# Attention with a mixture of experts on one core: two values products behind each other at every second step

## The chip, the cores and the metric

The kernel runs on one core of a Trainium2 chip. The metric is the device time of one execution in microseconds. The kernel before was timed in three runs: 875.62, 875.73 and 877.25 us, median 875.73 us. One more execution, the profiled one, is what all rows below come from.

## The reference

Input is x of shape (2, 1024, 128). It is normalised over its last axis, and the result goes into an attention layer and a layer of experts; both outputs are added to x. In the attention there are 16 heads of 64 for each of the 2 batch entries:

```
q = rmsnorm(x @ Wq) ; k = rmsnorm(x @ Wk) ; v = x @ Wv          # per head, 64 wide
gate = softplus(k . u_n / sqrt(D))                               # one number a key
bias = -dist * omega_eff * gate[key]  (causal, -inf above the diagonal)
attn = softmax(q @ k.T / sqrt(D) + bias)
y = attn @ v ; out = y @ Wproj
```

The experts: a router takes 8 of 32 experts for each token, at most 128 tokens an expert; each expert is two matrix products with silu(gate) * up between them, and its output is weighted and added to its tokens. Everything is computed to the accuracy of 32-bit floats.

## The kernel before, in words

The 16 heads times 2 batch entries are taken in 16 pairs of heads (a period each): the first period, 14 in loops and the last one. A period has two slots, a = 0 and a = 1, one for each head of the pair, and a slot has 12 steps. n = 2s + a numbers the heads.

A slot works through the causal part of a 1024 x 1024 score matrix, transposed: keys on partitions, queries along the free axis. `STC` lists its 12 chunks. Chunks 0 to 3 are the first 512 queries against 4 blocks of 128 keys, with widths 512, 384, 256 and 128; chunks 4 to 11 are the other 512 queries against 8 blocks, with widths 512 four times, then 512, 384, 256 and 128. At step i TensorE does, in the order written in `slot`:

- `score_chunk` i into one of two banks of `ST`: two matmuls (L465, L466) and, on a diagonal block, a bf16 matmul that adds the mask (L468). It waits until ScalarE has taken chunk i - 2 from that bank.
- a maximum chunk of the next head (`max_chunk`, L448 and on a diagonal L451) into one of two banks of `SM`, at the six steps i = 1 to 6 in slot 0 and 3 to 8 in slot 1; it waits until VectorE has reduced the chunk two before it (L901). `MAXC` lists these 12 chunks: widths 128, 256, 384, 512, then 512 with 128, 512 with 256, 512 with 384 and 512 with 512. At step i these are the chunks 2(i - first) and, further down, 2(i - first) + 1.
- `values_product` of a chunk (L567), which multiplies the exponentials of the chunk by the values and adds into `AV`. It lags the scores by `LAG` = 3 steps, so that at steps 0 to 2 it is the last three chunks of the slot before. It waits for the exponential of its chunk, at chunk 0 and 4 also until VectorE has taken the output of the slot before (L912).
- the second maximum chunk, and then whatever of the other work is written for that step.

That other work prepares the next pair in slot 0: the key and query projections at steps 1 and 3 (L366 to L368), the sums of squares for the norms at steps 5 and 7 (L395), the gate at step 8 (L401: 16 matmuls of two columns), the transposes of the bias rows at step 11 (L408). Slot 0 also has the output projection at steps 9 and 10 (L503); step 9 of both slots has the transpose of the row maxima (L458). Slot 1 has the experts at steps 2, 4 and 8 (L476, L485, L492) and the values of the next pair at steps 9 and 10. All of it shares two banks, `XB`, which are used in turn; each use waits until the use before of the same bank has been read. The gate uses the bank of the first query norm.

ScalarE, VectorE, GpSimd and SyncE each run their own program in the same steps, in an order written out by hand, and meet TensorE by semaphores. ScalarE at step i first takes scores i (L776, exponentials into one of four buffers of `PR`; it waits for the product of chunk i - 4, which read that buffer), then what its step adds: at steps 6 and 8 of slot 0 two logarithms and an exponential for the norms (L665, L667), at step 9 the row maxima (L698) and three small activations of the gate (L671 to L675), at step 11 two copies of bias rows (L681). VectorE reduces maxima, multiplies the norms in (L858, L863), makes the bias from the gate (L825 to L842) and normalises the outputs. GpSimd forms the low parts of queries and keys (L1131) and moves the experts' tokens. `slot` of TensorE, which the change touches, is called twice by `period`, and `period` once for each pair; behind the last period the products that are still open are issued by a loop of their own.

Of the kernel before, what the change touches and what calls it, by code (L numbers as in the profile page):

```python
# [57 lines left out]
NC = len(STC)  # L58
HALF_DONE = max(i for i, _s in enumerate(STC) if _s[1] == 0)
LAG = 3  # L60
# [39 lines left out]
def wait(eng, sem, value):  # L100

    if isinstance(value, int) and value <= 0:
        return
    eng.wait_ge(sem, value)


def layer(nc, x, w3, wproj, qw, kw, om, u, gwt, gup, dwn, cst, augq, out):
# [3 lines left out]
    with ctx:  # L111
# [249 lines left out]
        def _(pe):  # L361
# [49 lines left out]
            def prep(kind, s, p, bt, step):  # L411

                if step == 1:
                    pe.wait_ge(S["w_hi_ready"], p + 1)
                    pe.wait_ge(S["w_lo_ready"], p + 1)
                    for n in ("k0", "k1"):
                        project(kind, s, n, bt)
                elif step == 3:
                    for n in ("q0", "q1"):
                        project(kind, s, n, bt)  # L420
                elif step == 5:
                    pe.wait_ge(S["sq_ready"], 2 * p + 1)
                    for n in ("nk0", "nk1"):
                        head_norm(kind, s, n)
                elif step == 7:
                    pe.wait_ge(S["sq_ready"], 2 * p + 2)
                    for n in ("nq0", "nq1"):
                        head_norm(kind, s, n)
                elif step == 8:
                    pe.wait_ge(S["qk_ready"], 2 * p + 1)  # L430
                    pe.wait_ge(S["u2_ready"], p + 1)
                    gate(kind, s)
                elif step == 11:
                    pe.wait_ge(S["bias_ready"], p + 1)
                    for n in ("aug0", "aug1"):
                        bias_rows(kind, s, n)
# [6 lines left out]
            def max_chunk(n, b, a, i):  # L443

                ib, j0, w, diag = MAXC[i]
                wait(pe, S["max_taken"], NC * n + i - 1)
                o = SM[:, i % 2, 0:w]
                last = mm(o, QM[b][0:MROW, a, ib * P:(ib + 1) * P], KM[b][0:MROW, a, j0:j0 + w],  # L448
                          start=True, stop=not diag)
                if diag:  # L450
                    last = mm(SM[:, i % 2, w - P:w], ident_b, mask_qk, start=False, stop=True)  # L451
                last.then_inc(S["max_scores"], 1)

            def max_row(kind, s, name, n):

                o = spare(kind, s, name)
                pe.wait_ge(S["max_ready"], n + 1)
                nc.tensor.transpose(o[0:TB, 0:P], mcol[:, :], ident).then_inc(S["spare_ready"], 1)  # L458

            def score_chunk(n, b, a, i):  # L460
                jb, c, q0, w, diag = STC[i]
                wait(pe, S["probs_ready"], NC * n + i - 1)
                o = ST[:, i % 2, 0:w]
                keys = slice(jb * P, (jb + 1) * P)
                mm(o, KX[b][:, a, keys], QX[b][:, a, q0:q0 + w], start=True, stop=False)  # L465
                last = mm(o, KM[b][0:MROW + 1, a, keys], QM[b][0:MROW + 1, a, q0:q0 + w], start=False, stop=not diag)  # L466
                if diag:
                    last = mm(ST[:, i % 2, 0:P], ident_b, mask_kq, start=False, stop=True)  # L468
                last.then_inc(S["scores"], 1)
# [26 lines left out]
            def project_out(kind, s, p, halves):  # L496

                if 0 in halves:
                    pe.wait_ge(S["y_ready"], 4 * p + 4)
                    pe.wait_ge(S["wp_in"], 16 * (p + 1))  # L500
                for c in halves:
                    o = spare(kind, s, f"pr{c}")
                    mm(o, wp[:, :], Y[:, c * CH:(c + 1) * CH], start=True, stop=True).then_inc(S["spare_ready"], 1)  # L503
# [39 lines left out]
            def first_use(p, with_rows):  # L543

                pe.wait_ge(S["main_in"], 16 * MAIN * (p + 1))
                pe.wait_ge(S["bias_rows_0"], 2 * (p + 1))
                pe.wait_ge(S["bias_rows_1"], 2 * (p + 1))
                if with_rows:
                    pe.wait_ge(S["rows_in"], 16 * 8)
# [8 lines left out]
            def values_product(n, b, a, k):  # L558

                jb, c, q0, w, _ = STC[k]  # L560
                if k == 0 and a == 0:
                    pe.wait_ge(S["v_ready"], n + 2)
                if jb == 0:
                    wait(pe, S["y_ready"], 2 * n - 1 + c)
                o = AV[:, q0:q0 + w]
                pe.wait_ge(S["probs_ready"], NC * n + k + 1)
                mm(o, V[b][:, jb, a, :], PR[:, k % 4, 0:w], start=(jb == 0), stop=(jb == 4 * c + 3)  # L567
                   ).then_inc(S["pv_done"], 1)

            def slot(s, b, a, kind, bt, nxt):  # L570

                n = 2 * s + a
                nb = b if a == 0 else 1 - b
                pe.wait_ge(S["mrow_in"], 16 * (n + 1))
                if a == 0:
                    pe.wait_ge(S["cross_in"], 16 * CROSS * (s + 1))
                first = FIRST_MAX[a]
                for i in range(NC):
                    score_chunk(n, b, a, i)
                    if nxt and first <= i < first + 6:  # L580
                        if i == first and a == 1:
                            first_use(s + 1, False)
                        max_chunk(n + 1, nb, 1 - a, 2 * (i - first))
                    if i >= LAG:
                        values_product(n, b, a, i - LAG)
                    elif not (kind == "FIRST" and a == 0):

                        values_product(n - 1, 1 - b if a == 0 else b, 1 - a, NC + i - LAG)
                    if nxt and first <= i < first + 6:
                        max_chunk(n + 1, nb, 1 - a, 2 * (i - first) + 1)  # L590
                    if i == MAX_ROW[a] and nxt:
                        max_row(kind, s, "ma" if a == 0 else "mb", n + 1)
                    if a == 0 and i in PROJECT and kind != "FIRST":
                        project_out(kind, s, s - 1, (PROJECT.index(i),))
                    if a == 0 and kind != "LAST":
                        prep(kind, s, s + 1, bt, i)
                    if a == 1 and kind != "LAST":
                        prep_values(kind, s, s + 1, bt, i)
                    if a == 1:
                        moe_step(kind, s, b, i)  # L600
# [12 lines left out]
                period(2 * it + (NPAIR // 2 - 1), 1, "MID", 1)  # L613
                period(2 * it + NPAIR // 2, 0, "MID", 1)
            period(NPAIR - 1, 1, "LAST", 1)
            for k in range(NC - LAG, NC):
                values_product(2 * NPAIR - 1, 1, 1, k)
            project_out("FIN", 0, NPAIR - 1, (0, 1))

# [621 lines left out]
```

## Time and profile before

| | |
|---|---|
| median of 3 runs | 875.73 us |
| profiled execution, its own time | 875.74 us |
| its span, first to last instruction | 873.9 us |
| TensorE busy | 813.5 us, 93% |
| VectorE, ScalarE, GpSimd busy | 490.0, 476.2, 167.9 us |
| mean granted clock of TensorE | 0.956 |
| values products, L567 | 768 matmul instructions (two a product), 329.4 us |

The profile names engines PE (TensorE matmul), PEld (its weight loads), DVE (VectorE), ACT (ScalarE) and POOL (GpSimd). A timeline row has the start from the span's first instruction and a duration, both in microseconds, then engine, line, operation, what is written and read, the shape, a count where equal neighbours are merged, and in brackets the idle time before it with what ended it. Matmuls overlap in the records, and their ends are modelled: the distance from one start to the next tells more than the duration. A matmul that follows a 32-bit product is often recorded as started while that product still streams.

### The profile page before, as it was taken

Reading aid. Unit: us, or ns where it says so; the run is one execution under the profiler, and the core shown is the slowest. Engines: PE = TensorE matmul, PEld = TensorE weight load, DVE = VectorE, ACT = ScalarE, POOL = GpSimd, SP = SyncE. Lnnn points to the kernel's source line nnn. Section 1 sums busy time; section 2 is a strip of 40 time slices with the busy share of each in tenths; the row PEclk is TensorE's granted clock in tenths of the full one; section 3 lists DMA queues with packets and bytes.
Section 4 is the critical chain, followed back from the end, with each engine's and each line's share of the span. In section 5 each row is a group of like instructions: output and inputs, shape, how many; then the busy total and the mean of one; then the engine's idle time right before and its main releaser. Section 6 shows DMA issues by size and latency. Waiting matters only on the chain.

```text
span 873.9 us, 14246 instructions
## 1 busy us (share of the span) xinstructions
PE 813.5 (93%) x3922; PEld 536.7 (61%) x3922; DVE 490.0 (56%) x1008; ACT 476.2 (54%) x910; POOL 167.9 (19%) x123
## 2 busy tenths in 40 slices
PE   3728899999999999999999999999999999999995
PEld 2526566666657566666656566675656666665663
DVE  6676555656455555645555555655565465555632
ACT  2402646565564646566564756556564656656451
POOL 1011222111222212122221302122221211222201
PEclk9956999999999999999999999999999999999998
DMA  4270341516162342516143251616134151615204
GB/s 137 69 170 31 87 90 42 116 37 148 38 131 49 74 81 58 123 37 147 38 104 74 56 104 41 141 37 144 40 83 77 47 123 38 147 37 118 53 7 103
DMA packets 39873, 71.59 MB, mean 82 GB/s; under 512 B 6507, under 2 KB 25835, under 8 KB 39820
## 3 DMA queue, kind: packets, MB, share of 16 engines
q1 hardware_dynamic: 33164, 66.19, 33.0%
q0 software_dynamic: 6144, 4.72, 3.8%
q14 instruction: 40, 0.33, 0.1%
q8 instruction: 13, 0.21, 0.1%
q10 hardware_dynamic: 512, 0.13, 0.1%
HBM read 14.37 MB, written 5.65 MB: 23 GB/s over the span
## 4 chain that ended last, share of the span: by engine, by line
PE 86%; DVE 7%; ACT 2%; DMA 2%; issue 2%; ACTq 1%; DVEq 0%; SPq 0%
PE AV L567 27%; PE SM L448 9%; PE ST L465 9%; PE ST L466 8%; PE XB L395 6%; PE XB L401 4%; PE XB L366 4%; PE XB L368 3%; PE XB L367 3%; PE XB L503 2%; PE SM L451 2%; PE ST L468 2%; PE XB L408 2%; PE XB L485 2%; DVE gate_work L825 1%
## 5 line engine op out<-in xcount | busy, mean ns | idle before, releaser
L567 PE MATMUL AV<-probs,v 128*128 128x512 f32 (+3 forms) x768 | 329.4, 511 | 0.0
L776 ACT ACTIVATE probs<-ST 128x512 f32<-128x512 f32 (+3 forms) x384 | 186.2, 487 | 241.7 <-PE ST L468 161.4
L465 PE MATMUL ST<-cross 128*128 128x512 f32 (+3 forms) x384 | 196.0, 511 | 0.2 <-ACT probs L776 0.2
L448 PE MATMUL SM<-KM,QM 96*128 96x512 f32 (+3 forms) x384 | 186.8, 491 | 6.8 <-DVE row_max L901 4.1
L901 DVE TENSOR_REDUCE row_max_halves<-SM 128x1 f32<-128x512 f32 (+3 forms) x256 | 143.6, 587 | 85.8 <-PE SM L448 65.7
L567 PEld LDWEIGHTS AV<-probs,v 128*128 128x128 f32 x768 | 131.4, 197 | 10.3 <-issue 0.5
L466 PE MATMUL ST<-QM,KM 97*128 97x512 f32 (+3 forms) x384 | 134.4, 350 | 0.0
L1131 POOL TENSOR_TENSOR qk_sq<-qk,qk_hi 128x1024 f32<-128x1024 f32 x32 | 75.3, 2352 | 246.0 <-DVE qk_hi L863 246.0
L1154 POOL DMA_INDIRECT residual_and_experts<-expert_rows,slot_token_pair x32 | 51.4, 1607 | 347.2 <-DVE expert_rows L939 308.2
L901 DVE TENSOR_REDUCE row_max<-SM 128x1 f32<-128x128 f32 (+3 forms) x128 | 62.6, 491 | 74.4 <-PE SM L451 73.8
L448 PEld LDWEIGHTS SM<-KM,QM 96*128 96x128 f32 x384 | 75.0, 195 | 38.8 <-DVE row_max L901 12.4
L465 PEld LDWEIGHTS ST<-cross 128*128 128x128 f32 x384 | 75.7, 197 | 29.0 <-issue 12.9
L466 PEld LDWEIGHTS ST<-QM,KM 97*128 97x128 f32 x384 | 74.5, 194 | 26.8 <-issue 21.0
L395 PE MATMUL XB<-qk_sq,consts 128*128 128x512 f32 x128 | 61.1, 600 | 1.8 <-ACTq L658 1.3
L451 PE MATMUL SM<-mask_bf 128*128 128x128 bf16 x256 | 60.3, 235 | 0.0
L468 PE MATMUL ST<-mask_bf 128*128 128x128 bf16 x256 | 60.1, 235 | 0.0
L451 PEld LDWEIGHTS SM<-mask_bf 128*128 128x128 bf16 x256 | 25.4, 99 | 51.2 <-issue 44.9
L858 DVE SCALAR_TENSOR_TENSOR qk<-qk,qk_norm_weights,qk_sq 128x1024 f32<-128x1024 f32 x32 | 41.1, 1284 | 26.2 <-ACT qk_sq L667 22.6
L888 DVE COPY v<-XB 128x512 f32<-128x512 f32 x32 | 22.1, 692 | 56.3 <-PE XB L368 56.3
L912 DVE TENSOR_TENSOR y<-AV,inverse_sums 64x512 f32<-64x512 f32 x64 | 43.6, 680 | 16.0 <-ACT inverse_sums L711 9.3
L665 ACT ACTIVATE qk_sq<-XB,eps 128x512 f32<-128x512 f32 x64 | 43.8, 684 | 5.2 <-ACT qk_sq L665 2.8
L656 ACT ACTIVATE qk<-XB 128x512 f32<-128x512 f32 x64 | 38.0, 594 | 13.3 <-PE XB L368 7.4
(127 smaller groups left out, 1065.6 us busy)
## 6 DMA issues: line engine op xcount, KB each, us to landing
cross<-qk_hi SPq DMA_DIRECT2D x64, 256.0 KB, 5.2
cross<-qk_sq SPq DMA_DIRECT2D x64, 256.0 KB, 6.7
KM<-qk_hi SPq DMA_DIRECT2D x32, 256.0 KB, 3.8
QM<-qk_hi SPq DMA_DIRECT2D x32, 256.0 KB, 3.7
w_raw<-in_w SPq DMA_DIRECT2D x17, 192.0 KB, 2.5
w_gate_up<-in_gup SPq DMA_DIRECT2D x16, 192.0 KB
w_down<-in_dwn SPq DMA_DIRECT2D x16, 96.0 KB
token_table<-attn_out_T SPq DMA_DIRECT2D x1, 1280.0 KB, 6.0
```

The costliest lines, as they stand in the source:

```text
L395: mm(o, blk_ones, SQ[:, t, c * CH:(c + 1) * CH], start=True, stop=True).then_inc(S["spare_ready"], 1)
L448: last = mm(o, QM[b][0:MROW, a, ib * P:(ib + 1) * P], KM[b][0:MROW, a, j0:j0 + w], start=True, stop=not diag)
L451: last = mm(SM[:, i % 2, w - P:w], ident_b, mask_qk, start=False, stop=True)
L465: mm(o, KX[b][:, a, keys], QX[b][:, a, q0:q0 + w], start=True, stop=False)
L466: last = mm(o, KM[b][0:MROW + 1, a, keys], QM[b][0:MROW + 1, a, q0:q0 + w], start=False, stop=not diag)
L468: last = mm(ST[:, i % 2, 0:P], ident_b, mask_kq, start=False, stop=True)
L567: mm(o, V[b][:, jb, a, :], PR[:, k % 4, 0:w], start=(jb == 0), stop=(jb == 4 * c + 3)).then_inc(S["pv_done"], 1)
L665: fn(SQ[:, t, c * CH:(c + 1) * CH], o, ACT.Ln, bias=eps[:, 0:1]).then_inc(free, 1)
L776: fn(PR[:, i % 4, 0:w], ST[:, i % 2, 0:w], ACT.Exp).then_inc(S["probs_ready"], 1)
L901: last = v.tensor_reduce(o, SM[:, i % 2, 0:w], axis=AX.X, op=ALU.max).then_inc(S["max_taken"], 1)
L1131: g_.tensor_tensor(LO[:, t, :], RAW[:, t, :], HI[:, t, :].bitcast(f32), ALU.subtract).then_inc(done, 1)
L1154: g_.indirect_dma_start(out=total, out_offset=bass.IndirectOffsetOnAxis(ap=idxc[b][:, e:e + 1], axis=0), in_=YW[:, e, :], in_offset=None, ...
```

## The change

At even steps no values product is issued; at odd steps the two of chunks i - 3 and i - 2 are, one directly behind the other. The place in the step is the same, between the two maximum chunks. Steps 0 to 2 of a slot belonged to chunks 9, 10 and 11 of the slot before; now step 1 has its chunks 10 and 11, and chunks 8 and 9 are at step 11 of their own slot. The loop behind the last period has two products left instead of three.

```diff
--- before.py
+++ after.py
@@ -581,11 +581,13 @@
                         if i == first and a == 1:
                             first_use(s + 1, False)
                         max_chunk(n + 1, nb, 1 - a, 2 * (i - first))
-                    if i >= LAG:
-                        values_product(n, b, a, i - LAG)
-                    elif not (kind == "FIRST" and a == 0):
-
-                        values_product(n - 1, 1 - b if a == 0 else b, 1 - a, NC + i - LAG)
+                    if i % 2 == 1:
+                        for k in (i - LAG, i - LAG + 1):
+                            if k >= 0:
+                                values_product(n, b, a, k)
+                            elif not (kind == "FIRST" and a == 0):
+
+                                values_product(n - 1, 1 - b if a == 0 else b, 1 - a, NC + k)
                     if nxt and first <= i < first + 6:
                         max_chunk(n + 1, nb, 1 - a, 2 * (i - first) + 1)
                     if i == MAX_ROW[a] and nxt:
@@ -613,7 +615,7 @@
                 period(2 * it + (NPAIR // 2 - 1), 1, "MID", 1)
                 period(2 * it + NPAIR // 2, 0, "MID", 1)
             period(NPAIR - 1, 1, "LAST", 1)
-            for k in range(NC - LAG, NC):
+            for k in range(NC - LAG + 1, NC):
                 values_product(2 * NPAIR - 1, 1, 1, k)
             project_out("FIN", 0, NPAIR - 1, (0, 1))
```

## Rows read from the trace of the kernel before

**Rows 1.** The page, parts 1 and 4: busy time, chain of waits by engine.
```profile
PE 813.5 (93%) x3922; PEld 536.7 (61%) x3922; DVE 490.0 (56%) x1008; ACT 476.2 (54%) x910; POOL 167.9 (19%) x123
PE 86%; DVE 7%; ACT 2%; DMA 2%; issue 2%; ACTq 1%; DVEq 0%; SPq 0%
```

**Rows 2.** Waits of TensorE, 90 to 850 us: total us, times, longest.
```profile
PE XB L408 <- DVE attn_out_T L842: 6.3, 7, 2.0
PE XB L401 <- ACT qk_sq L665: 5.4, 15, 0.4
```

**Rows 3.** Timeline of TensorE, steps 7 to 11 of one slot 0.
```profile
440.76 1.02 PE L567 MATMUL AV<-probs,v 128*128 128x512 f32 x2
441.62 1.88 PE L395 MATMUL XB<-qk_sq,consts 128*128 128x512 f32 x4
...
443.80 0.23 PE L468 MATMUL ST<-mask_bf 128*128 128x128 bf16 x1
...
445.30 1.95 PE L401 MATMUL XB<-u_pair,qk 128*128 128x2 f32 x16 [0.35 <-ACT qk_sq L665]
...
447.61 1.08 PE L567 MATMUL AV<-probs,v 128*128 128x512 f32 x2
448.52 0.27 PE L458 MATMUL XB<-consts,row_max 128*8 128x128 f32 x1
...
453.61 1.26 PE L408 MATMUL XB<-consts,attn_out_T 128*128 128x128 f32 x8 [0.72 <-DVE attn_out_T L842]
```

**Rows 4.** Timeline of ScalarE, steps 8 and 9 of the same slot.
```profile
444.07 0.60 ACT L776 ACTIVATE probs<-ST 128x512 f32<-128x512 f32 x1 [0.57 <-PE ST L468]
444.56 0.68 ACT L665 ACTIVATE qk_sq<-XB,eps 128x512 f32<-128x512 f32 x1
...
448.91 0.27 ACT L698 ACTIVATE minus_max_row<-XB 8x128 fp32r<-8x128 f32 x1 [0.61 <-PE XB L458]
```

**Rows 5.** Timelines of VectorE and GpSimd, steps 9 to 11 of the same slot.
```profile
450.83 1.54 DVE L825 SCALAR_TENSOR_TENSOR gate_work<-gate_work 128x16 f32<-128x16 f32 x1 [0.27 <-ACT gate_work L675]
...
453.30 0.18 DVE L842 TENSOR_TENSOR attn_out_T<-gate_work,attn_out_T 128x16 f32<-128x16 f32 x1
...
449.98 2.36 POOL L1131 TENSOR_TENSOR qk_sq<-qk,qk_hi 128x1024 f32<-128x1024 f32 x1 [2.31 <-DVE qk_hi L863]
```

**Rows 6.** Timelines of TensorE and VectorE, slot 0, steps 4 and 5.
```profile
434.73 0.40 PE L448 MATMUL SM<-KM,QM 96*128 96x512 f32 x1
434.97 0.81 PE L567 MATMUL AV<-probs,v 128*128 128x384 f32 x2
...
436.32 0.40 PE L448 MATMUL SM<-KM,QM 96*128 96x512 f32 x1
...
435.17 0.69 DVE L901 TENSOR_REDUCE row_max_halves<-SM 128x1 f32<-128x512 f32 x1 [1.85 <-PE SM L448]
```

**Rows 7.** Timelines of TensorE and VectorE, slot 0, chunks 4 and 2.
```profile
431.51 0.48 PE L448 MATMUL SM<-KM,QM 96*128 96x512 f32 x1
...
430.85 0.56 DVE L901 TENSOR_REDUCE row_max<-SM 128x1 f32<-128x384 f32 x1 [1.61 <-PE SM L451]
```

**Rows 8.** Timelines of TensorE and VectorE, slot 1, step 7 and chunk 6.
```profile
415.44 0.50 PE L448 MATMUL SM<-KM,QM 96*128 96x512 f32 x1
415.77 1.02 PE L567 MATMUL AV<-probs,v 128*128 128x512 f32 x2
...
414.69 0.69 DVE L901 TENSOR_REDUCE row_max_halves<-SM 128x1 f32<-128x512 f32 x1 [0.43 <-PE SM L448]
```

**Rows 9.** Timelines of ScalarE and TensorE, slot 1, steps 0 and 2.
```profile
406.56 0.60 ACT L776 ACTIVATE probs<-ST 128x512 f32<-128x512 f32 x1 [0.28 <-ACT KM L681]
...
407.58 0.28 PE L466 MATMUL ST<-QM,KM 97*128 97x256 f32 x1
```

**Rows 10.** Windows, gate to gate: length, busy by engine, granted clock, DMA.
```profile
395.33:445.30 49.97, 49.62 (x241) 32.59 (x241) 27.62 (x54) 29.41 (x56) 9.84 (x7) 0.97 0.38 81
445.30:494.69 49.39, 48.32 (x240) 31.71 (x240) 28.59 (x54) 29.33 (x56) 10.38 (x8) 1.00 0.38 82
```

## Prediction

> **What bounds the kernel now.** I read the page first: its first part and its chain of waits [rows 1]. TensorE is busy 93% of the span, VectorE and ScalarE little more than half, and 86% of the chain that ended last is TensorE. The reader is to see that a change of TensorE's order costs nothing by itself (the same 768 matmul instructions of the products are issued) and matters only through what TensorE waits for. So I went on to TensorE's waits between 90 and 850 us [rows 2]. Only two come back: the gate matmuls (L401) wait for a ScalarE logarithm (L665) in all 15 passes that prepare a next pair, and the bias transposes (L408) wait for VectorE's L842 in 7 of them. Then the timelines of one such pass around these two waits [rows 3 to 5], then the places where a product stands between two uses of one buffer [rows 6 to 9], last the windows from one gate to the next, for the clock [rows 10].
>
> I call a product by its chunk k, a maximum chunk by M and its number. Head slot a=0 is the first of a pair, a=1 the second.
>
> **What moves.** At every odd step i the change issues products i-3 and i-2; even steps have none. So product k even stays at step k+3, and product k odd comes one step earlier. Nothing is added or removed, no DMA moves. The semaphore waits hold: exp i waits for product i-4, which is issued at the same step as before for even i and a step sooner for odd i; product i-2 needs the same exponential that the scores of step i have just waited for; products 0 and 4, which wait for VectorE's normalised output, keep steps 3 and 7. What is lost is cover: whatever waited behind an odd product at an even step now waits with nothing in front of it.
>
> Price of a product: 512 columns take 0.86 us (L567 at 440.76 to L395 at 441.62), and 0.91 behind a mask matmul (447.61 to 448.52) [rows 3]. In proportion 384 columns take 0.64, 256 take 0.43, 128 take 0.22.
>
> **The gate, step 8 of slot a=0.** Its bank is freed by the logarithm of the first query norm, and ScalarE runs that behind exp 8, which waits for scores 8. The rows: last score matmul (L468) 443.80, exp 444.07, logarithm 444.56 with 0.68, gate 445.30 [rows 3, 4]. The gate follows the mask matmul of the scores by 1.50 us, and ScalarE had sat idle 0.57 before that exp, so the chain starts at TensorE. Product 5 now runs inside these 1.50 us. After the change it stands in step 7, ahead of scores 8. Scores 8 come 0.86 later, the chain of 1.50 starts 0.86 later, and nothing covers it. The gate moves by 0.86, and TensorE's wait there grows from about 0.5 to 1.45 us. Bounds: 0.36, if exp 8 (0.50 until the logarithm begins) were not in the way, and 0.98, the whole product with its start behind a mask; I take 0.86. Sum: 15 x 0.86 = 12.9 us.
>
> **The bias transposes, step 11.** Behind the gate products 6 and 7 now both stand in step 9, ahead of the row-maximum transpose L458, which so comes 0.86 later after the gate; L698 and the three small activations behind it shift with it. But VectorE's L825, 1.54 us long for 16 columns, ends when GpSimd's L1131 (449.98 with 2.36) ends [rows 4, 5]. Beginning at 451.69 instead of 450.83 on the rows' time it still ends there, so L408 stands as far behind the gate as before. Product 9 (0.64) moves into step 11, ahead of L408, and fills that much of its wait. Where TensorE waits there now, 0.64 comes back; bounds are -0.64 and +0.22 (if L825 shifts by the whole 0.86). Where it does not wait, nothing.
>
> **The maximum chunks.** Two score buffers alternate, so M(j) waits until VectorE has reduced M(j-2). At even steps the product between two chunks goes.
> - a=0, M8: M6 at 434.73, its reduction ends at 435.17 + 0.69 = 435.86, M8 at 436.32. Product 1 (0.64) leaves that gap: M8 would be ready at 435.68 and can start 0.05 behind the reduction, at 435.91: a wait of 0.23. A chunk that waited has its weights still to load: such a one takes 0.33 to the next start (415.44 to 415.77), one that did not 0.24 (434.73 to 434.97) [rows 6, 8]. With 0.10 for that, 0.33.
> - a=0, M4: reduction of M2 ends at 431.41, M4 now at 431.51. Product 11 (0.22) leaves: 431.29 against 431.46, a wait of 0.17 [rows 7].
> - a=1, M8: it starts at 415.44 and M6's reduction ends at 414.69 + 0.69 = 415.38, so there is no slack today; product 3 (0.22) leaves, all of it becomes wait, 0.22 [rows 8].
>
> Sum 0.72 per pass, 10.8 us in 15. Bounds 0 (the two engines settle into another rhythm) and 1.0 (each with a reload). I take 0.72, since all three are differences of rows.
>
> **Scores 2 of a=1.** They wait for exp 0, which ScalarE runs only behind the two bias copies L681 and which ends at 407.16; the second score matmul starts at 407.58 [rows 9]. Product 9 (0.64) leaves the stretch between L408 and it, product 11 (0.22) joins: 407.16, against about 407.44 (0.05, a reload of 0.12, half a 512-column pass of 0.22). Between 0 and 0.28; I take 0.2, 3.0 us in 15.
>
> **The clock.** TensorE's granted clock fell to half (1.2 of 2.4 GHz) behind 8 of the 15 gates, each time once; before it TensorE had done nothing for 2.3 us but wait and run 16 matmuls of two columns. A window with a fall is 49.97 us, one without 49.39 [rows 10]; of the 14 windows of this kind 8 have a mean clock of 0.97 and 6 of 1.00. After the change the idle stretch is 3.2 us, so falls become likelier. By how much no row tells: from 8 to 15. I take 10: two more at 0.57 are 1.1 us, and L408's 0.64 comes back in the 5 passes without a fall, -3.2 us.
>
> **Sum.** 12.9 - 3.2 + 10.8 + 3.0 + 1.1 = 24.6 us. The profiled execution took 875.74 us (span 873.9 and 1.8 around it), the median is 875.73. Forecast: 900.3 us. A measurement of this kernel can tell about 0.2% from no change.
>
> **Rivals.**
> *Only the gate pays.* The maxima and scores 2 find their rhythm again, because VectorE has idle time and a delay at M4 gives M8 its slack. Against it: M8 of a=1 has none today. Sum 12.9 - 0.64 x 7 + 2.0 (two thirds of scores 2) = 10.4: 886.1 us.
> *The clock falls behind every gate.* Then L408 never waits and 7 falls are added: 12.9 + 10.8 + 0.28 x 15 + 7 x 0.57 = 31.9: 907.6 us. For it: nearly the same stretch already makes it fall in 8 of 15 cases. The Trainium skill, "TensorE: Matmul & The Clock Gate", Part 1, says that the low clock is the default and that activity is what lifts it; by that rule a longer quiet stretch speaks for this rival, and the trace agrees so far that every fall in the steady part follows a gate.
> *Pairs are cheaper.* This is the other side. A product behind a mask matmul took 0.91, one not behind it 0.86, and a reload costs 0.10: if each pair saves both, 0.15 x about 190 pairs = 28.5, and the time is 871.8 us, faster. It decides from 0.13 per pair. Against it: the mask matmul stays, and what now follows it (M, the next scores or the gate) pays instead. In the Trainium skill the same page, section "LDWEIGHTS (loading the stationary operand)", has a load take columns divided by 1.2 in ns, an estimate of 107 ns for 128 columns; by that rule a product is long enough to hide the next load and a mask matmul of half that time is not. The trace's 0.05 and 0.10 agree in kind, but it holds for any successor.
>
> **Chances.** Forecast 0.50 (its own range 894 to 905), only the gate 0.25, a fall at every gate 0.17, pairs cheaper 0.05, other 0.03. The range 886 to 908 reaches from the first rival to the second. Faster by over 0.2%: 0.05; within: 0.02; slower: 0.93.
>
> **What would show it.** Right: L401 starts 1.50 behind L468 with about 1.4 us of TensorE idle in all 15 passes; L408's wait falls to a quarter or goes; new waits of L448 for L901 at M4 and M8; more than 8 clock falls. Wrong: a gate that waits 0.5 us as now (then the chain does not start at scores 8), no wait at M8, or products of a pair that together take clearly less than 1.7 us.

## The result, and the profile after

The changed kernel takes 914.06 us (median of four runs), the kernel before beside it 876.06 us: a ratio of 1.0437, 95% interval 1.0417 to 1.0458. It is slower, as forecast, but by 38 us where 24.6 were forecast, and it lies above the upper end of the range.

The page of the changed kernel, parts 1 and 4 (busy time; chain of waits by engine), against [rows 1]:

```profile
span 912.4 us, 14232 instructions
PE 841.6 (92%) x3922; PEld 552.2 (61%) x3922; DVE 478.9 (52%) x1008; ACT 473.1 (52%) x910; POOL 167.7 (18%) x123
PE 86%; DVE 7%; DMA 3%; ACT 2%; issue 1%; ACTq 0%; DVEq 0%; SPq 0%
```

The same 3922 matmuls are there, and the chain looks as before. TensorE's own busy time has grown by 28 us (813.5 to 841.6) with not one instruction more. Some 19 of these are a lower clock, as worked out below; short waits that lie under the modelled end of the matmul before them count as busy too, such as that of M8 below.

TensorE's waits of the changed kernel, 90 to 885 us (total us, times, longest), against [rows 2]:

```profile
PE XB L401 <- ACT qk_sq L667: 19.0, 15, 1.4
PE XB L408 <- DVE attn_out_T L844: 1.4, 1, 1.4
```

The gate's wait has gone from 5.4 to 19.0 us and is still there in all 15 passes. The wait of the bias transposes has all but gone (7 times to 1).

Timelines of the changed kernel, first TensorE, then ScalarE, around the gate of one pass, against [rows 3, 4]:

```profile
461.47 0.23 PE L468 MATMUL ST<-mask_bf 128*128 128x128 bf16 x1
462.96 2.24 PE L401 MATMUL XB<-u_pair,qk 128*128 128x2 f32 x16 [1.26 <-ACT qk_sq L667]
...
461.73 0.60 ACT L778 ACTIVATE probs<-ST 128x512 f32<-128x512 f32 x1 [1.18 <-PE ST L468]
```

The gate starts 1.49 us behind the mask matmul of scores 8, as it did before (1.50), but product 5 no longer stands in between. ScalarE had been idle for 1.18 us before that exponential (0.57 before): the chain begins at TensorE and comes later by product 5, as the prediction had it.

Timeline of TensorE in the changed kernel at M4 and, below it, M8 of slot 0, against [rows 6, 7]:

```profile
447.73 0.23 PE L468 MATMUL ST<-mask_bf 128*128 128x128 bf16 x1
447.96 0.50 PE L448 MATMUL SM<-KM,QM 96*128 96x512 f32 x1
...
452.59 0.40 PE L466 MATMUL ST<-QM,KM 97*128 97x512 f32 x1
453.05 0.50 PE L448 MATMUL SM<-KM,QM 96*128 96x512 f32 x1
```

The maximum chunk now comes straight behind the scores, with nothing between them. M8's start is 0.46 behind the second score matmul, where 512 columns stream in some 0.22: the other 0.24 are a wait.

Now the clock. Windows of the changed kernel: three from one gate to the next, then two stretches inside such passes. The columns are the window and its length, the busy time of PE, PEld, DVE, ACT and POOL with instruction counts, the granted clock, the DMA share and GB/s. Against [rows 10]:

```profile
98.95:148.81 49.86, 47.06 (x237) 31.30 (x237) 26.21 (x52) 28.95 (x56) 9.55 (x8) 1.00 0.37 81
254.24:305.97 51.73, 50.34 (x241) 32.84 (x241) 27.15 (x54) 29.11 (x56) 10.38 (x8) 0.97 0.36 78
305.97:359.43 53.46, 52.06 (x241) 33.67 (x241) 27.15 (x54) 29.29 (x56) 9.84 (x8) 0.94 0.35 76
...
256.25:259.66 3.41, 3.41 (x7) 1.48 (x7) 2.12 (x3) 0.49 (x1) 0.74 (x1) 0.50 0.15 49
307.45:314.28 6.83, 6.83 (x16) 3.37 (x15) 2.15 (x3) 1.25 (x4) 2.34 (x1) 0.50 0.46 119
```

Before, TensorE fell to half its clock (1.2 of 2.4 GHz) behind 8 of 15 gates, for 3.4 us each: 27.3 us at the low clock between 90 and 845 us. Such a stretch at the low clock is called a fall here. Now it falls behind 14 of 15, and five of these falls last 6.8 us: 64.9 us at the low clock. Of the 14 windows from gate to gate one has a mean clock of 1.00, eight 0.97 and five 0.94. This last kind, "double" below, does not exist in the kernel before.

### The profile page after: what moved, and what is told of

Same layout as the page of the kernel before. It is cut to its first block, busy times and chain, and to the rows that moved or that the text cites. A ratio compares the mean times of both kernels' runs of the same rounds, so it can differ in the third digit from the quotient of the medians.

```text
span 912.4 us, 14232 instructions
## 1 busy us (share of the span) xinstructions
PE 841.6 (92%) x3922; PEld 552.2 (61%) x3922; DVE 478.9 (52%) x1008; ACT 473.1 (52%) x910; POOL 167.7 (18%) x123
## 4 chain that ended last, share of the span: by engine, by line
PE 86%; DVE 7%; DMA 3%; ACT 2%; issue 1%; ACTq 0%; DVEq 0%; SPq 0%
PE AV L567 29%; PE SM L448 9%; PE ST L465 8%; PE ST L466 7%; PE XB L395 6%; PE XB L401 4%; PE XB L366 3%; PE XB L368 3%; PE XB L367 3%; PE XB L503 3%; DVE row_max_halves L903 3%; PE ST L468 2%; PE SM L451 2%; PE XB L485 2%; PE XB L408 1%
## 5 line engine op out<-in xcount | busy, mean ns | idle before, releaser
L778 ACT ACTIVATE probs<-ST 128x512 f32<-128x512 f32 (+3 forms) x384 | 183.4, 487 | 250.2 <-PE ST L468 164.5
L567 PE MATMUL AV<-probs,v 128*128 128x512 f32 (+3 forms) x768 | 307.2, 525 | 0.0
L567 PEld LDWEIGHTS AV<-probs,v 128*128 128x128 f32 x768 | 144.3, 201 | 77.2 <-issue 55.1
L465 PE MATMUL ST<-cross 128*128 128x512 f32 (+3 forms) x384 | 185.7, 484 | 0.3 <-DMA QM<-minus_max_row 0.2
L448 PE MATMUL SM<-KM,QM 96*128 96x512 f32 (+3 forms) x384 | 151.4, 432 | 8.8 <-DVE row_max L903 4.1
L903 DVE TENSOR_REDUCE row_max<-SM 128x1 f32<-128x128 f32 (+3 forms) x128 | 59.9, 489 | 74.5 <-PE SM L451 74.4
L401 PE MATMUL XB<-u_pair,qk 128*128 128x2 f32 x256 | 35.1, 268 | 21.5 <-ACT qk_sq L667 19.0
L700 ACT ACTIVATE minus_max_row<-XB 8x128 fp32r<-8x128 f32 x32 | 8.5, 266 | 83.1 <-PE XB L458 83.1
L401 PEld LDWEIGHTS XB<-u_pair,qk 128*128 128x128 f32 x256 | 33.7, 212 | 23.7 <-ACT qk_sq L667 19.6
```

The costliest lines, as they stand in the source:

```text
L401: last = mm(o[:, 2 * j:2 * j + 2], RAW[:, 1, j * P:(j + 1) * P], U2[:, :], start=True, stop=True)
L778: fn(PR[:, i % 4, 0:w], ST[:, i % 2, 0:w], ACT.Exp).then_inc(S["probs_ready"], 1)
L903: last = v.tensor_reduce(o, SM[:, i % 2, 0:w], axis=AX.X, op=ALU.max).then_inc(S["max_taken"], 1)
```

## The experiments

The experiments that move products write their places as a table; step 12 + x is step x of the next slot, and line numbers shift by some lines. Before, product k stands at step k + 3; after, even k at k + 3 and odd k at k + 2.

```diff
-                    if i % 2 == 1:
-                        for k in (i - LAG, i - LAG + 1):
...
+                    if not (kind == "FIRST" and a == 0):
+                        for k in range(NC):
+                            if PLACE[1 - a][k] == NC + i:
+                                values_product(n - 1, 1 - b if a == 0 else b, 1 - a, k)
+                    for k in range(NC):
+                        if PLACE[a][k] == i:
+                            values_product(n, b, a, k)
```

**1. The change, with product 5 of slot 0 back at step 8.** It stands between scores 8 and the gate again.

```diff
-PLACE = ([3, 3, 5, 5, 7, 7, 9, 9, 11, 11, 13, 13],
+PLACE = ([3, 3, 5, 5, 7, 8, 9, 9, 11, 11, 13, 13],
          [3, 3, 5, 5, 7, 7, 9, 9, 11, 11, 13, 13])
```

> The changed kernel with one product moved back: in slot 0, product 5 is issued at step 8 again, behind scores 8 and ahead of the gate. All other pairs stay. Theory A (gate and clock: product 5 was the cover of the gate's wait, and the longer quiet stretch makes the clock fall behind nearly every gate and stay down twice as long behind some): the gate waits 0.5 us again, 7 to 9 falls, none of double length, 884 to 890 us. Theory B (the waits cost, the clock falls for other reasons and stays as it is in the changed kernel): only 15 x 0.86 = 12.9 come back, 901 us.

Measured: 892.12 us (ratio 1.0175, 1.0158 to 1.0192). Its waits and two windows from gate to gate:

```profile
PE XB L403 <- ACT qk_sq L670: 5.4, 15, 0.4
...
251.41:300.96 49.55, 48.98 (x241) 31.95 (x241) 27.79 (x55) 29.13 (x56) 10.15 (x8) 1.00 0.37 81
300.96:351.83 50.87, 50.39 (x241) 32.88 (x241) 27.06 (x54) 29.26 (x56) 10.07 (x7) 0.97 0.36 79
```

One product's place is worth 22 us of the 38. The gate's wait is back at 5.4 us and there is no double fall. But there are 13 falls, not the 7 to 9 that I expected, and that is why the time is above 884 to 890. A fall costs 1.3 us here (50.87 less 49.55). So the same wait at the gate gives 8 falls in one kernel and 13 in another; the length of the wait does not set the number alone.

**2. The kernel before, with product 5 of slot 0 alone moved to step 7.**

```diff
-PLACE = ([3, 4, 5, 6, 7, 8, 9, 10, 11, 12, 13, 14],
+PLACE = ([3, 4, 5, 6, 7, 7, 9, 10, 11, 12, 13, 14],
          [3, 4, 5, 6, 7, 8, 9, 10, 11, 12, 13, 14])
```

> The kernel before with one product moved: in slot 0, product 5 is issued at step 7 behind product 4, nothing at step 8. No other pair. Theory A: the gate waits 1.44 us in 15 passes (12.9 us), 13 to 15 clock falls, 3 to 6 of them of double length, so 897 to 904 us, with no wait at the maximum chunks. Theory B: 876 + 12.9 = 889 us with 8 falls.

Measured: 896.52 us (1.023, 1.0213 to 1.0247), just below the 897 to 904 expected. Waits, and three windows from gate to gate:

```profile
PE XB L403 <- ACT qk_sq L670: 19.0, 15, 1.4
PE XB L410 <- DVE attn_out_T L847: 4.0, 6, 0.7
...
200.76:251.01 50.25, 48.28 (x240) 31.84 (x240) 28.68 (x54) 29.35 (x56) 9.78 (x8) 1.00 0.37 80
251.01:303.45 52.44, 51.18 (x240) 33.83 (x240) 27.33 (x54) 29.41 (x56) 10.37 (x8) 0.93 0.36 78
303.45:354.30 50.85, 49.58 (x241) 32.73 (x241) 27.88 (x54) 29.41 (x56) 9.85 (x8) 0.97 0.36 78
```

One product makes most of it by itself: +20.5 us. The pass without a fall is 0.86 longer than before (50.25 against 49.39 in [rows 10]), the price of product 5 to the hundredth. The rest is the clock: 10 falls (fewer than expected), of which 6 are double. A single fall costs 0.60 here, because the wait at the bias transposes (0.7 us in the passes without a fall) absorbs a part of it; a double one costs 2.2.

**3. The change, with the gate's wait filled.** Five matmuls whose results nobody reads (512 columns, into the score bank that is free) stand ahead of the gate.

```diff
+                        if i == 8:
+                            pe.wait_ge(S["probs_ready"], NC * n + i)
+                            for _ in range(5):
+                                mm(ST[:, (i + 1) % 2, :], KX[b][:, a, 0:P], QX[b][:, a, 0:CH], start=True, stop=True)
                         prep(kind, s, s + 1, bt, i)
```

> The changed kernel, with five score matmuls of 512 columns whose results nobody reads put between scores 8 and the gate (about 1.2 us of work inside the wait of 1.44 us, into the score bank that scores 9 overwrite). The wait for the logarithm stays. Theory A: the gate starts as late as in the changed kernel, but TensorE is quiet for 2 us only; 0 to 3 clock falls, the wait of L408 comes back with about 0.25 us, 885 to 894 us. Theory B (the waits and not the clock): 910 to 915 us.

Measured: 898.89 us (1.0255, 1.0237 to 1.0272). Windows of a pass without and one with a fall:

```profile
254.37:304.71 50.34, 50.10 (x245) 32.90 (x245) 27.63 (x54) 29.10 (x56) 10.76 (x8) 1.00 0.37 80
304.71:356.47 51.76, 51.56 (x245) 33.53 (x245) 27.14 (x54) 29.22 (x56) 9.83 (x8) 0.97 0.36 78
```

Five more matmuls in each pass, and 15.2 us less. The work itself fits into the wait; what goes is the double falls (5 to 0) and four of the others (14 to 10). This shows that the clock takes a part of the 38 us that no list of waits names. Both expectations missed, though: ten falls remain. About 2.0 us are still quiet at each gate, a gap of 0.24 and the 1.8 us of the gate's own 16 two-column matmuls. The first row gives what the change costs in a pass when the clock stays up: 50.34 against 49.39 or 49.42 before, so 0.92 to 0.95. (The only window of the changed kernel without a fall is its first, which has four instructions fewer: 49.86 against 48.70 for the first one before, so 1.16 there.) The second gives the price of a fall: 1.42.

**4. The change, with the maximum chunks covered again.** Products 1 and 9 of slot 0 and 3 and 11 of slot 1 are moved.

```diff
-PLACE = ([3, 3, 5, 5, 7, 7, 9, 9, 11, 11, 13, 13],
-         [3, 3, 5, 5, 7, 7, 9, 9, 11, 11, 13, 13])
+PLACE = ([3, 4, 5, 5, 7, 7, 9, 9, 11, 12, 13, 13],
+         [3, 3, 5, 6, 7, 7, 9, 9, 11, 11, 13, 14])
```

> The changed kernel with four products of a pass moved back to where they stood: 11 to step 2 and 1 to step 4 of slot 0, 3 to step 6 of slot 1, 9 to step 0 of slot 1. Product 5 and the others stay paired. Theory A: the waits at the maximum chunks 4, 8 and 8 go (0.65 us a pass), and that at the second scores of slot 1 (0.15), but product 9 no longer stands ahead of L408; the gate waits 1.44 us, 13 to 15 falls, 900 to 905 us. Theory B (maxima and pairs carry most of the loss): under 895 us.

Measured: 905.19 us (1.0319, 1.0298 to 1.0339), 8.9 us less than the change. The waits at M4 and M8 are gone, and the gate's stays:

```profile
PE XB L403 <- ACT qk_sq L670: 19.1, 15, 1.4
PE XB L410 <- DVE attn_out_T L847: 2.4, 7, 1.2
```

The maxima's 10.8 do not come back whole: the bias transposes wait again (2.4 us, seven times), and there are 15 falls, three of them double. The time is just above the 900 to 905 expected.

**5. The kernel before, with four pairs per period where nothing waits.** Product 3 of slot 0 moves to step 5, products 5, 7 and 9 of slot 1 to steps 7, 9 and 11.

```diff
-PLACE = ([3, 4, 5, 6, 7, 8, 9, 10, 11, 12, 13, 14],
-         [3, 4, 5, 6, 7, 8, 9, 10, 11, 12, 13, 14])
+PLACE = ([3, 4, 5, 5, 7, 8, 9, 10, 11, 12, 13, 14],
+         [3, 4, 5, 6, 7, 7, 9, 9, 11, 11, 13, 14])
```

> The kernel before with four pairs a pass where, by its trace, nothing waits: product 3 of slot 0 behind product 2 at step 5, and in slot 1 product 5 at step 7, product 7 at step 9 and product 9 at step 11. About 63 pairs. Theory A (a pair is worth nothing by itself, only lost cover and the clock cost): 874 to 878 us. Pairs cheaper, as in the prediction's third rival (0.15 us each): 866.5 us. Pairs dearer (theory B, a pair costs what the changed kernel lost, 38 us over 190 pairs, 0.2 each): 888 us.

Measured, in twelve runs: 874.47 us (0.9985, 0.9975 to 0.9994), with 8 falls as before. The 64 pairs save 1.3 us (0.5 to 2.2 by the interval): 0.02 us a pair. Pairs are neither cheap nor dear in themselves, and both rivals on that (866.5 and 888 us) fall.

**6. Pairs at the even steps.**

```diff
+PLACE = ([2, 4, 4, 6, 6, 8, 8, 10, 10, 12, 12, 14],
+         [2, 4, 4, 6, 6, 8, 8, 10, 10, 12, 12, 14])
```

> The change with the other parity: two products at every even step (i-3 and i-2 again), none at odd ones. The same number of pairs. Products 5 and 6 now stand between scores 8 and the gate. Theory A: no wait at the gate, TensorE quiet for 1.8 us only; but L408 stands as far behind the gate as before with less in between, and maximum chunk 5 of slot 0 and 10 of slot 1 lose their cover, about 1.2 us a pass: 885 to 900 us, depending on how many clock falls are left, none of double length. Theory B (pairs cost as such): 905 us and more, like the changed kernel.

Measured: 926.76 us (1.0578, 1.0562 to 1.0595), the slowest kernel of all. Its waits of TensorE, 90 to 840 us, and a pass without a fall:

```profile
PE XB L410 <- DVE attn_out_T L847: 25.0, 14, 3.0
PE SM L450 <- DVE row_max_halves L906: 8.2, 14, 0.6
PE XB L368 <- DVEq L948: 7.2, 14, 0.5
PE SM L450 <- DVE row_max L906: 2.8, 14, 0.2
...
256.37:308.49 52.12, 48.95 (x242) 32.13 (x241) 28.77 (x54) 29.04 (x57) 10.40 (x8) 1.00 0.36 77
```

The gate's wait is gone from the list, as my theory had it, but others have come: a product that covers the gate is one that no longer covers the bias transposes, the maxima and a projection. The rival's number came out (905 or more), but not its reason: experiment 5 has the price of a pair. I had counted what the gate gains and not what the other places lose. The six falls of this kernel do not follow the gate at once; they begin 7 to 10 us after its start, in or behind the wait of the bias transposes. One of them lasts 6.8 us: it begins inside the longest of these waits (3.0 us).

**7. The kernel before, with the gate behind scores 9.** The 16 matmuls run one chunk of scores later, when the logarithm has long been done.

```diff
+                    if a == 0 and kind != "LAST" and i == 9:
+                        prep(kind, s, s + 1, bt, 8)
...
-                    if a == 0 and kind != "LAST":
+                    if a == 0 and kind != "LAST" and i != 8:
```

> The kernel before (one product at each step) with the gate's 16 matmuls behind scores 9 instead of ahead of them. Theory A: scores 9 (0.5 us) fill what is left of the gate's wait, the gate starts when it does now and its wait is gone; the gain is taken back at L408, which stands a fixed time behind the gate, except in the passes with a clock fall; fewer falls: 869 to 873 us. If the wait at the gate were harmless: 876 us.

Measured: 872.52 us (0.9959, 0.9946 to 0.9973). One wait of TensorE is left between 90 and 840 us, and a pass is as long as one without a fall before:

```profile
PE XB L410 <- DVE attn_out_T L849: 19.2, 15, 2.5
...
444.58:493.99 49.41, 48.22 (x241) 31.86 (x240) 28.78 (x54) 29.25 (x56) 10.36 (x8) 1.00 0.38 82
```

The gate waits no more, and of eight falls one is left, 9 us behind its gate. But a later gate makes the bias rows later, and the bias transposes take the whole gain back (6.3 to 19.2 us). What stays is what the falls had cost.

**8. As 7, with the bias transposes in step 0 of slot 1** behind product 9, and their copies by ScalarE and VectorE in step 1.

```diff
-                    if a == 0 and kind != "LAST" and i != 8:
+                    if a == 0 and kind != "LAST" and i not in (8, 11):
                         prep(kind, s, s + 1, bt, i)
+                    if a == 1 and kind != "LAST" and i == 0:
+                        prep(kind, s, s + 1, bt, 11)
...
+                    if a == 1 and kind != "LAST" and i == 1:
+                        prep(kind, s, s + 1, 1 - b, 11)
```

> As the run with the gate behind scores 9, and L408 moved from step 11 of slot 0 to step 0 of slot 1, behind product 9, with the two copies on ScalarE and on VectorE at step 1 of slot 1. Theory A: both waits of the kernel before go, 0.5 and 0.9 us a pass; 852 to 866 us, the lower end without clock falls, the upper with 8 to 10 of them at 1.4 us. If TensorE finds a new wait for the bias rows ahead of the first maximum chunk of slot 1: 870 us and more.

Measured: 868.86 us (0.9913, 0.9898 to 0.9927), just above what was expected, with no fall behind any gate. A wait has come that I had not named: the experts' transposes need the bank that ScalarE's copies free.

```profile
PE XB L478 <- ACTq L693: 12.9, 15, 0.9
```

**9. As 3, with the gate itself broken up:** a 512-column matmul whose result nobody reads stands behind its 4th, 8th and 12th matmul.

```diff
+                    if kind != "PRO" and j in (1, 3, 5):
+                        mm(ST[:, 1, :], KX[0][:, 0, 0:P], QX[0][:, 0, 0:CH], start=True, stop=True)
```

> The changed kernel with five throwaway score matmuls in the gate's wait, as in the run with the filled wait, and three more between the gate's own 16 matmuls, behind the 4th, 8th and 12th of them. Those three add 0.7 us of work a pass that nothing hides. Theory A (the falls come from TensorE's quiet stretch at the gate): no clock fall is left, every pass is 50.8 to 51.1 us, 892 to 897 us, so faster than the filled wait alone (898.9) in spite of the added work. Theory B (falls have another cause): 898.9 + 10 = 909 us with about 10 falls.

Measured: 898.84 us (1.0261, 1.0241 to 1.028), the same as experiment 3. A pass without and one with a fall:

```profile
252.40:303.43 51.03, 50.77 (x248) 33.48 (x248) 27.70 (x54) 29.11 (x56) 10.38 (x8) 1.00 0.36 79
610.08:662.51 52.43, 52.24 (x248) 34.19 (x248) 27.14 (x54) 29.23 (x56) 9.84 (x8) 0.97 0.36 77
```

Three matmuls make every pass 0.69 longer (51.03 against 50.34), and eight of the ten falls go. The two cancel: 15 times 0.7 against 8 times 1.4. Two falls are left where I had expected none, so the time misses the 892 to 897. These are the two:

```profile
100.74:104.15 3.41, 3.41 (x7) 1.38 (x6) 1.98 (x2) 0.49 (x1) 1.14 (x1) 0.50 0.04 10
612.74:616.15 3.41, 3.41 (x7) 1.55 (x8) 2.16 (x3) 0.49 (x1) 0.69 (x1) 0.50 0.00 0
```

That breaking up the gate takes the other eight away is not shown, since the traces offer another reason. The two falls start 512.0 us apart, ten times 51.20; and 51.20 us is what lies between two single falls in neighbouring passes in the kernel before, in the changed one and in experiments 1, 3, 4, 5, 10 and 12. Counted in such steps from the first fall, the place of a fall lies 1.43 to 2.49 us behind the start of the 13 gates that have none, which is ahead of the gate's end (2.64), and 2.66 and 2.88 us behind the two that have one. In experiment 3, counted in the same way, there are falls at 1.89 to 2.83 us and none at 1.35 to 1.69, with the gate's end at 1.95. So the earliest place of a fall has moved with the end of the gate, and passes of about 51.1 us, nearly the step itself, kept the place ahead of it.

**10. The kernel before, with the lost cover of the maxima alone.** Product 1 of slot 0 moves to step 3, products 3 and 11 of slot 1 to 5 and 13.

```diff
+PLACE = ([3, 3, 5, 6, 7, 8, 9, 10, 11, 12, 13, 14],
+         [3, 4, 5, 5, 7, 8, 9, 10, 11, 12, 13, 13])
```

> The kernel before with the three products moved whose absence the prediction priced at the maximum chunks: product 1 of slot 0 to step 3, product 3 of slot 1 to step 5, product 11 of slot 1 to step 1 of the next slot 0. Everything else as before. Theory A: waits of 0.25, 0.25 and 0.17 us, of which 0.1 a pass was there before: 0.6 to 0.75 us a pass, 885 to 888 us with as many clock falls as before. Rival (the two engines find another rhythm, the prediction's first rival): 874 to 879 us.

Measured: 888.56 us (1.0151, 1.0136 to 1.0167), just above the 885 to 888 expected, with 9 falls. A pass without and one with a fall:

```profile
450.69:500.83 50.14, 48.94 (x240) 31.80 (x241) 28.60 (x54) 29.35 (x56) 10.36 (x8) 1.00 0.37 81
500.83:551.60 50.77, 50.28 (x241) 32.52 (x241) 27.24 (x54) 29.37 (x56) 9.86 (x7) 0.97 0.37 80
```

The rhythm does not find itself again (that rival had 874 to 879). From start to start on TensorE the three chunks take 0.25, 0.25 and 0.17 us more, 0.67 in a pass, and a pass without a fall is 0.75 longer than the 49.39 of [rows 10].

**11. As 8, with ScalarE's two copies at step 0**, behind the exponential of chunk 0 and ahead of that of chunk 1.

```diff
-                    if a == 1 and kind != "LAST" and i == 1:
+                    if a == 1 and kind != "LAST" and i == 0:
                         prep(kind, s, s + 1, 1 - b, 11)
```

> The kernel with the gate behind scores 9 and the bias transposes in step 0 of slot 1, with ScalarE's two bias copies one step earlier, behind exp 0 and ahead of exp 1. In the run without that, the experts' transposes (step 2 of slot 1) waited 1.03 us for the bank that these copies free. Theory: that wait goes, exp 1 is not late because scores 1 end when the copies do; 0.8 us a pass, 854 to 859 us, no clock fall. If the wait only moves (to the bias copies of VectorE ahead of maximum chunk 0): 864 us and more.

Measured: 856.31 us (0.9781, 0.9766 to 0.9796): faster than both kernels. A pass:

```profile
436.18:484.61 48.43, 48.40 (x241) 31.96 (x240) 28.77 (x54) 29.18 (x56) 10.36 (x8) 1.00 0.39 84
```

TensorE is busy for 48.40 of 48.43 us: next to nothing waits, and the clock is full. Moving the uses away from the producers, instead of the cover away from the uses, gives 19 us where the change lost 38.

**12. The kernel before, with each pass 0.8 us longer.** Four matmuls whose results nobody reads stand behind slot 1's transpose of the row maxima, far from the gate.

```diff
+                        if a == 1:
+                            for _ in range(4):
+                                mm(SM[:, 0, :], KX[b][:, a, 0:P], QX[b][:, a, 0:CH], start=True, stop=True)
```

> The kernel before with four throwaway matmuls of 512 columns behind the row-maximum transpose of slot 1, where TensorE waits for nothing: the pass gets 0.94 us longer, and the gate, its wait (0.52 us) and everything around it stay. Theory C (what decides whether a gate brings a clock fall is also where in time the gates come to lie, so the length of the pass; with product 5 back there were 13 falls at the same wait): a pass with a fall is 50.9 us as in that run, 10 to 13 falls, 892 to 894 us. Theory A as it stood (only the length of the quiet stretch at the gate decides): 8 falls, 890 us.

Measured: 890.23 us (1.0155, 1.0137 to 1.0173), 10 falls, one of them not behind its gate but 8 us later. Two windows from gate to gate:

```profile
402.26:452.46 50.20, 49.14 (x244) 32.43 (x245) 28.66 (x54) 29.37 (x56) 9.85 (x7) 1.00 0.38 81
452.46:503.23 50.77, 50.42 (x245) 33.14 (x245) 27.23 (x54) 29.35 (x56) 10.39 (x8) 0.97 0.37 80
```

This was to tell whether the length of a pass sets the number of falls, since a fall's distance behind its gate grows from pass to pass, by about 0.3 us in experiment 1. Here it grows by about 0.4 (2.05, 2.49, 2.88, 3.30), three or four passes with a fall are followed by two without, where the kernel before has one or two with a fall between those without. So the length of a pass takes part, as the first theory had it; the totals alone, 10 against 8, would not tell. The time is that of the other theory (890) because the four matmuls cost 0.81 a pass and not 0.94: 15 times 0.81 and two falls at 0.58 are 13.3 us, and 13.5 were measured.

## Why the prediction was right and wrong, step by step

The times from start to start on TensorE, 90 to 840 us, summed for each place and compared between the two kernels, give the terms of the sum:

| step | forecast, us | measured, us |
|---|---|---|
| gate, cover of product 5 gone | 12.9 | 12.9 |
| bias transposes | -3.2 | -5.8 |
| maximum chunks | 10.8 | 11.1 |
| scores 2 of a=1 | 3.0 | about 2 |
| clock: more falls | 1.1 | 18.8 |
| sum | 24.6 | 39 (span: 38.5) |

The clock's 18.8 is half of the time that was added at the low clock (64.9 less 27.3 us). The forecast's 0.57 a fall was already less what the bias transposes give back, so these two rows are best read together: -2.1 forecast, 13.0 measured.

*The gate: right.* The time from the start before it to its own start, beyond what it takes without a wait, went from 0.52 to 1.447 us in every pass. Fifteen times that is 13.9; product 5 had also paid 0.07 for standing behind a mask matmul, which is saved, so 12.9 are left. Experiments 1 and 2 show that product 5 does it, from both sides.

*The maximum chunks: right.* M8 of both slots 7.1 us in 28, M4 2.4 us in 14, and 1.6 us more for late weights of the matmuls behind them. Experiment 10 shows the same by itself.

*Scores 2 of a=1: right in place, somewhat smaller.* In 11 passes the first score matmul comes 0.15 late and the second about 0.12; less what the second had lost before, this is about 2.

*The bias transposes: right in kind, too small.* Where the clock falls they do not wait, and it fell in nearly all passes. So this gave back 5.8 us and not 3.2.

*The clock: wrong, and this is the step that failed.* "I take 10: two more at 0.57 are 1.1 us" was too low in the count and in the kind of fall. The working by passes shows it. Forecast: ten passes with one fall, 50.53 + 1.21 = 51.74 each (0.57 and the 0.64 that the bias transposes can no longer give), and five of 50.53. Measured: one without (50.34, from experiment 3), nine with a single fall of 51.8, five with a double one of 53.45. Ten by 51.74 and five by 50.53 are 770.1; 50.34, nine by 51.8 and five by 53.45 are 783.8. The difference is 13.7 us, and the forecast missed by 13.8. So the pass with a single fall was sized to 0.1 us, in part by luck: held against experiment 3, the pass without one was put 0.2 too long and the price of its fall 0.2 too low. Four more falls, some 4.8 us, and the five double ones at 1.7 more than forecast for a single one, 8.5 us, are the miss.

The double fall had no place in the prediction, not in the rivals either: *a fall at every gate* gave 907.6 since it took each fall once and at 0.57. What makes a fall double can be read from the records. In the changed kernel and experiments 2 and 4, where the gate waits 1.45 us, 14 falls began within 1.5 us of the gate's start, while its two-column matmuls still ran, and each lasted 6.8 us. Every fall that began 1.6 to 3.4 us behind a gate's start, in any kernel run here, lasted 3.4. In kernels with a gate wait of 0.5 us none began before 1.68. In two passes of the changed kernel, the first with a double fall and the second with a single one, this can be seen at the gate:

```profile
305.97 2.25 PE L401 MATMUL XB<-u_pair,qk 128*128 128x2 f32 x16 [1.26 <-ACT qk_sq L667]
...
411.23 1.95 PE L401 MATMUL XB<-u_pair,qk 128*128 128x2 f32 x16 [1.26 <-ACT qk_sq L667]
```

The first gate's end already runs at the low clock (2.25 us for 16 matmuls against 1.95). That the long wait is the cause is shown by experiments 1 and 3: with the wait back at 0.5 us, or filled, no fall is double. That a fall at the gate needs its wait is shown by experiments 7, 8 and 11: where the gate does not wait, its 16 matmuls brought none at any of 15 gates. That these small matmuls take part too is argued only: in experiment 3 falls follow them behind a gap of 0.24 us, while the same gap at M8, between long matmuls, is followed by none.

At the same wait of 0.5 us there are 8, 8, 9, 10 and 13 falls in five kernels (before and experiments 5, 10, 12 and 1). The traces show how these numbers come about. In all five a fall at a gate starts 1.68 to 3.33 us behind the gate's start. Two in neighbouring passes start 51.20 us apart, so from pass to pass the place moves later by 51.20 less the pass: by 1.2 us in the kernel before (49.97), by 0.4 in experiments 10 and 12 (50.8), by 0.3 in experiment 1 (50.9). When it has passed 3.33, one or two passes follow without a fall. So falls come at most two in a row before and in experiment 5, three in 10, four in 12 and seven in 1. In the changed kernel a pass with a single fall is 51.8 long, so the place comes some 0.6 us nearer to the gate each time, until it lies within 1.5 us and the fall is double. What fixes the 51.20 us, no run shows. Each count is that of one profiled execution; over the runs of the kernel before the mean clock goes from 0.950 to 0.959, where one fall makes 0.002, so 8, 9 and 10 alone would be hardly apart.

The Trainium skill, "TensorE: Matmul & The Clock Gate", section "HAM oscillation — how this bites in real kernels", tells of a kernel in which a wait for a DMA, some 3 to 5 us in every tile, brings the low clock back in every tile. The changed kernel shows the same pattern in 14 of its 15 passes, with a wait of 1.45 us ahead of small matmuls; the kernel before, with 8 of 15, shows that a wait of 0.5 us does so in some passes only.

*The rivals.* Only the gate pays: refuted by experiment 10 (+13 us, where it had 0 for the maxima). Pairs are cheaper: refuted by experiment 5, 0.02 us a pair where 0.13 was the point of decision. By what the prediction worked out there from the Trainium skill's rule on loads ("TensorE: Matmul & The Clock Gate", section "LDWEIGHTS (loading the stationary operand)"), a product hides the load that follows and a mask matmul does not. The 0.07 that product 5 saves at its new place agrees, and it is lost again behind other masks, as the argument against that rival said.

## What to carry to other kernels

Work that stands between a producer's chain and its consumer is cover: before moving it, look for every wait that ends in its shadow, and price the loss from the row where the chain starts. A wait of TensorE has a second price, its clock: read the granted clock from one such place to the next, and bound a longer quiet stretch by a fall in every pass, each longer than those seen so far. In these kernels the number of falls hangs on the length of a pass as well, so two counts can be compared only with that length in view. To be rid of a wait, move the consumer one chunk of work back and follow what then comes late (experiments 7, 8 and 11), as each gain was first taken back by the next wait.

## What the hardware showed that was not expected

- In the steady part, stretches at 1.2 GHz came in two lengths, 3.4 us and 6.8 us, and all 15 of 6.8 us on record began while TensorE was still in a quiet stretch (14 in that of the gate, one in a wait of 3.0 us). A single one costs 0.58 us where a later wait absorbs a part of it (49.97 against 49.39 in [rows 10]) and 1.3 to 1.4 where little is left; a double one costs 2.2 and 3.1.
- Two single falls in neighbouring passes start 51.20 us apart in eight kernels, though the passes are 49.9 to 51.9 us long. So which gates have a fall follows also from the length of a pass.
- Work whose result is thrown away paid: five matmuls of 512 columns in every pass made the changed kernel 15.2 us faster.
- Sixteen matmuls of two columns, 1.95 us of busy time in the row above, were followed by falls at 10 of 15 gates behind a gap of only 0.24 us (experiment 3), and by none at a gate that did not wait (experiments 7, 8 and 11).
